# Layer norms of a two-layer vision tower: the reciprocal root moved to GpSimd, and shorter lags of the stages behind it

## The edit

`GpSimd` adds the epsilon to the variance and raises the sum to the power -0.5, for each tile in the blocks that end in 2 and 7, and for all 16 tiles at once behind the first mixture. The roots on ScalarE and the reciprocals on VectorE at these places are gone, as is the early root that fetched ScalarE's table ahead of the last attention. In the block that ends in 2 the lags of norm, turn, copy and gate fall by four steps; in the one that ends in 7 by one.

```diff
+        neg_half = sb("neg_half", [P, 1])
...
             def _(pool):
+                nc.gpsimd.memset(neg_half[:, :], -0.5)
...
                 for slot in range(2, RING):
                     nc.gpsimd.memset(v_slots[slot], 0.0).then_inc(v_clean, 1)
+                for t in range(NT):
+                    pool.wait_ge(ln2, 2 * t + 2)
+                    nc.gpsimd.tensor_scalar(sdevs[:, 0, t:t + 1], meanvars[:, t, 1:2], EPS, None, ALU.add).then_inc(sdev2, 1)
+                    pool.wait_ge(sdev2, t + 1)
+                    nc.gpsimd.tensor_tensor(sdevs[:, 1, t:t + 1], sdevs[:, 0, t:t + 1], neg_half[:, 0:1], ALU.pow)\
+                        .then_inc(inv2, 1)
...
-                unrolled(NT, [(gate, 13), (turn_x, 12), (project, 6), (turn_o, 5), (attend, 4), (turn_p, 2)])
+                unrolled(NT, [(gate, 9), (turn_x, 8), (project, 6), (turn_o, 5), (attend, 4), (turn_p, 2)])
...
-                def deviation(t):
-                    if t % GROUP != GROUP - 1:
-                        return
-                    act.wait_ge(ln2, 2 * t + 2)
-                    tiles = slice(t + 1 - GROUP, t + 1)
-                    nc.scalar.activation(sdevs[:, 0, tiles], meanvars[:, tiles, 1], ACT.Sqrt, bias=eps[:, 0:1])\
-                        .then_inc(sdev2, 1)
...
-                unrolled(NT, [(exponent, 1), (copy_x, 12), (deviation, 7), (keep_ot, 5), (keep_p, 3), (keep_o, 4)])
+                unrolled(NT, [(exponent, 1), (copy_x, 8), (keep_ot, 5), (keep_p, 3), (keep_o, 4)])
...
                 def norm(t):
-                    if t % GROUP == 0:
-                        dve.wait_ge(sdev2, t // GROUP + 1)
-                        nc.vector.reciprocal(sdevs[:, 1, t:t + GROUP], sdevs[:, 0, t:t + GROUP]).then_inc(inv2, 1)
-                        dve.wait_ge(inv2, t // GROUP + 1)
+                    dve.wait_ge(inv2, t + 1)
...
-                unrolled(NT, [(keep_gate, 13), (share, 2), (norm, 11), (residual, 6), (shift, 0)])
+                unrolled(NT, [(keep_gate, 9), (share, 2), (norm, 7), (residual, 6), (shift, 0)])
...
+                pool.wait_ge(ln3, 2 * NT)
+                nc.gpsimd.tensor_scalar(sdevs[:, 0, :], meanvars[:, :, 1], EPS, None, ALU.add).then_inc(sdev3, 1)
+                pool.wait_ge(sdev3, 1)
+                nc.gpsimd.tensor_tensor(sdevs[:, 1, :], sdevs[:, 0, :], neg_half[:, 0:1].broadcast_to([P, NT]), ALU.pow)\
+                    .then_inc(inv3, 1)
...
-                act.wait_ge(ln3, 2 * NT)
-                nc.scalar.activation(sdevs[:, 0, :], meanvars[:, :, 1], ACT.Sqrt, bias=eps[:, 0:1]).then_inc(sdev3, 1)
...
-                dve.wait_ge(sdev3, 1)
-                nc.vector.reciprocal(sdevs[:, 1, :], sdevs[:, 0, :]).then_inc(inv3, 1)
...
-                nc.scalar.activation(sdev[:, 0:1], eps[:, 0:1], ACT.Sqrt)
...
                 def norm(t):
-                    dve.wait_ge(sdev7, t + 1)
-                    nc.vector.reciprocal(sdevs[:, 1, t:t + 1], sdevs[:, 0, t:t + 1]).then_inc(inv7, 1)
                     dve.wait_ge(inv7, t + 1)
...
-                unrolled(NT, [(keep_gate, 8), (order, 8), (norm, 5), (residual, 3), (lower, 0)])
+                unrolled(NT, [(keep_gate, 7), (order, 7), (norm, 4), (residual, 3), (lower, 0)])
...
-                unrolled(NT, [(gate, 7), (turn_x, 6), (project, 3), (turn_o, 1)])
+                unrolled(NT, [(gate, 6), (turn_x, 5), (project, 3), (turn_o, 1)])
...
-                unrolled(NT, [(copy_x, 6), (deviation, 4), (keep_ot, 1), (lift, 0)])
+                unrolled(NT, [(copy_x, 5), (keep_ot, 1), (lift, 0)])
...
             def _(pool):
+                for t in range(NT):
+                    pool.wait_ge(ln7, 2 * t + 2)
+                    nc.gpsimd.tensor_scalar(sdevs[:, 0, t:t + 1], meanvars[:, t, 1:2], EPS, None, ALU.add).then_inc(sdev7, 1)
+                    pool.wait_ge(sdev7, t + 1)
+                    nc.gpsimd.tensor_tensor(sdevs[:, 1, t:t + 1], sdevs[:, 0, t:t + 1], neg_half[:, 0:1], ALU.pow)\
+                        .then_inc(inv7, 1)
```

More of the change, by code:

```diff
@@ L1794, in keep_ot @@
                         .then_inc(ot7, 1)
[L1796 to L1799, removed]
                 def copy_x(t):
```

## The program it belongs to

```python
def _layernorm(x, axis=-1, eps=1e-05):
    m = jnp.mean(x, axis=axis, keepdims=True)
    v = jnp.var(x, axis=axis, keepdims=True)
    return (x - m) / jnp.sqrt(v + eps)
...
    h = _L0_tok_ref(x, 16, L0_tok_proj_weight, L0_tok_proj_bias, L0_tok_pinv)
    h = h + _L0_attn_ref(_layernorm(h, axis=-1), ...)
    h = h + _L0_ffn_ref(_layernorm(h, axis=-1), ...)
    h = h + _L1_attn_ref(_layernorm(h, axis=-1), ...)
    h = h + _L1_ffn_ref(_layernorm(h, axis=-1), ...)
```

## Baseline

| | before |
|---|---|
| median of three runs | 780.01 us |
| the profiled execution's own time | 780.36 us |
| its span in the profile | 778.2 us |
| TensorE busy | 644.7 us, 83% |
| VectorE busy | 420.2 us, 54% |
| ScalarE busy | 268.2 us, 34% |
| GpSimd busy | 177.7 us, 23% |
| granted TensorE clock, mean | 0.843 of full |

### Its profile

How to read it: one execution, slowest core, us unless ns; L and a number is a source line. 1 busy time by engine, 2 the same in 40 slices (tenths; PEclk the granted TensorE clock), 3 DMA queues, 4 the chain that set the end, 5 groups by cost and what they waited for, 6 DMA issues and landing times. The chain is left out here.

```text
span 778.2 us, 14534 instructions
## 1 busy us (share of the span) xinstructions
PE 644.7 (83%) x4576; PEld 465.9 (60%) x4576; DVE 420.2 (54%) x1102; ACT 268.2 (34%) x653; POOL 177.7 (23%) x190
## 2 busy tenths in 40 slices
PE   6699996949988999999937522696699999999991
PEld 6689995947863555555523211474267777777771
DVE  0156664148737566464666897787644344444440
ACT  0123332416631111111127793652034444344340
POOL 3011211040003000000035252000235445554422
PEclk9799998558978999999975555555699999999997
DMA  9733221245002000000000042889112233222323
GB/s 288 145 95 101 80 77 20 47 116 75 7 1 32 2 1 1 1 0 1 0 0 1 6 49 25 189 232 315 34 38 45 49 49 49 44 45 48 49 21 96
DMA packets 93958, 48.12 MB, mean 62 GB/s; under 512 B 68037, under 2 KB 86630, under 8 KB 93862
## 3 DMA queue, kind: packets, MB, share of 16 engines
q1 hardware_dynamic: 80498, 33.52, 18.3%
q0 software_dynamic: 10048, 11.51, 8.6%
q10 hardware_dynamic: 3348, 2.28, 1.3%
HBM read 35.52 MB, written 13.31 MB: 63 GB/s over the span
## 5 line engine op out<-in xcount | busy, mean ns | idle before, releaser
L1861 POOL DMA_INDIRECT sums_of<-xn,token_i x39 | 61.8, 1584 | 100.0 <-ACT xn L1839 94.6
L1770 PE MATMUL bank<-weights,big 128*128 x468 | 82.7, 327 | 1.4 <-ACT big L1830 1.4
L1022 DVE SCALAR_TENSOR_TENSOR h<-bank,comb,h 128x192 f32<-128x192 f32 x144 | 50.2, 410 | 58.9 <-PE bank L938 58.9
L1770 PEld LDWEIGHTS bank<-weights,big 128*128 128x128 f32 x468 | 75.1, 190 | 2.2 <-issue 2.2
L925 PE MATMUL bank<-xnT,weights 128*128 128x512 f32 x144 | 69.9, 609 | 0.5 <-PEq L624 0.5
L966 ACT ACTIVATE qks<-bank 128x512 f32<-128x512 f32 x36 | 21.5, 597 | 133.8 <-PE bank L929 130.0
L938 PEld LDWEIGHTS bank<-weights,qks 128*128 128x128 f32 x288 | 47.0, 193 | 30.8 <-issue 16.3
L938 PE MATMUL bank<-weights,qks 128*128 128x192 f32 x288 | 57.7, 345 | 4.5 <-DVE qks L1013 3.8
L1745 PE MATMUL bank<-qks,big 128*128 x156 | 57.0, 488 | 0.8 <-ACT big L1816 0.6
L1854 POOL DMA_INDIRECT xnT<-x_rows,token_i x39 | 38.2, 980 | 72.5 <-DVE token_i L1620 60.9
L1830 ACT ACTIVATE big<-bank,b1c 128x128 f32<-128x128 f32 x117 | 34.4, 365 | 46.7 <-PE bank L1759 46.7
(11 more groups left out here) (292 smaller groups left out, 1196.5 us busy)
## 6 DMA issues: line engine op xcount, KB each, us to landing
xload<-in_x SPq DMA_DIRECT2D x16, 384.0 KB, 3.1
weights<-in_L_ffn_W SPq DMA_DIRECT2D x8, 576.0 KB, 7.3
big<-in_L_tok_proj_weight SPq DMA_DIRECT2D x4, 576.0 KB, 8.2
qks<-in_L_ffn_W SPq DMA_DIRECT2D x4, 576.0 KB, 5.8
qks<-in_L_ffn_W SPq DMA_DIRECT2D x12, 192.0 KB, 6.0
v_scratch<-vt POOLq DMA_DIRECT2D x32, 48.0 KB, 2.1
pos_scratch<-big SPq DMA_DIRECT2D x8, 192.0 KB, 1.9
xload<-pos_scratch SPq DMA_DIRECT2D x8, 192.0 KB, 2.9
```

The costliest lines, as they stand in the source:

```text
L1022: nc.vector.scalar_tensor_tensor(tile, bank[6 + k // 2][:, (k % 2) * E:(k % 2 + 1) * E], comb[:, ds(blk * TPB + k, 1), e:e + 1].rearrange( ...
L1770: mm = nc.tensor.matmul(bank[6 + u][:, 0:E], hiddenT[:, u, c * P:(c + 1) * P], w2_all[:, ds(expert, 1), c, :].rearrange("p a n -> p (a n)" ...
L1861: pool.indirect_dma_start(out=sums_of, out_offset=bass.IndirectOffsetOnAxis(ap=token_i[:, t:t + 1], axis=0), in_=xn[:, t % 2, :], in_offse ...
```

## Forecast, written ahead of the run

It took TensorE to bound the first attention's steady part, with a slow drain behind, and VectorE to be nearly full in the last attention. Sum: 780.0 - 4.5 - 1.0 = 774.5 us, range 770.5 to 778.5 us.

## Measured

The kernel now needs 1.4% more time.

The changed kernel takes 790.79 us (median of four runs, 790.07 to 792.03), and the kernel before took 780.0 us on the same chip (779.02 to 780.8). The ratio is 1.0141, with a 95% interval of 1.0127 to 1.0154: slower by 10.8 us, where 5.5 us less were forecast.

A forecast was written before the change was run, and what follows sets the result against it.

The forecast's parts named there:

- The root on 16 columns about breaks even: Behind the first mixture: moving the root on 16 columns to GpSimd would neither gain nor lose time.
- Two short instructions take 0.5 us from moments to norm, 1 us in all, and one step fewer gives 2 us: Last attention: GpSimd's answer takes 0.5 us, costing 1 us in all; one step fewer gives 2.0 us; gain 1.0 us.
- The first attention gains 4.5 us: First attention: a drain shorter by four steps, less work moved into the steady part, plus table loads gone, gains 4.5 us.
- 8.8 less 4.8: First attention: four steps fewer take 8.8 us off the drain; those tiles' turns and gates bring 4.8 us back.
- The 0.5 us for the table loads: First attention: table loads of 1.28 us leave ScalarE, which is not the bound; 0.5 us allowed as gain.
- A power over 1.5 us is the way to a slower kernel, 782 us: Both attentions: such a power makes VectorE wait 1 us more at 12 of 16 last-attention tiles; slower had chance 0.08.

## Afterwards

### Why the prediction was wrong

**The main cause of the slower kernel is the time that GpSimd needs between elementwise instructions and an all-reduce, and a GpSimd answer that VectorE asks for too soon.** Together with the slow power of 16 columns they cost 14.5 us behind the first mixture and the last attention: 5.0 us for the changeover and about 2.6 for the power behind the mixture, 4.6 for the short lag and 2.4, as far as the waits show, for the changeover in the last attention. The first attention earned 5.2 us against it.

**"The root on 16 columns about breaks even": this is the step that failed first.** The prediction put this term at nothing and gave no row for it. The stretch behind the first mixture grew by 7.2 us, from 98.2 to 105.4. The power took 2.95 us on GpSimd, where ScalarE's root and VectorE's reciprocal had taken 0.31 and 0.24 us. And the all-reduce behind it started 5.85 us after the power's end, though its operand was there 5.25 us before it started. With the root and the reciprocal put back there alone the kernel took 783.6 us (1.0051 of before, where the change took 1.0141). With the last attention's layer norm put back as well it took 773.9 us; one addition of a single column on GpSimd, read by nobody, ahead of the all-reduce then brought the gap back (6.23 us) and made it 779.6 us. So the changeover is shown to be a cost of its own. The power's share is read from the traces alone, about 2.6 us: the last moments came 3.6 us earlier than before, VectorE's product that needs the power only 0.9 us earlier.

The row that told of it was read and not understood. The rows shown before the change have GpSimd's 16 additions of 192 columns with 7.0 us idle ahead of them, put down to "issue". That was one gap of 6.98 us, with nothing to wait for; GpSimd's work before it was an all-reduce and then memsets. It cost nothing there, since the sums were first read at 500.9 us, 75 us later, and the prediction took the duration from that row and left the idle time. The Trainium skill, "GPSIMD Engine Reference", section "Instruction dispatch", says that the first call to freshly loaded code pays about 6 us with no instruction of its own in the profile; the gaps of 5.85 and 6.23 us agree with that in size, and they came although GpSimd had already run such an all-reduce some 130 us earlier. That code is loaded in these gaps isn't shown by the traces, only that the time passes when the kind of work changes.

**"Two short instructions take 0.5 us from moments to norm, 1 us in all, and one step fewer gives 2 us": wrong in the size of the answer, and in what it costs.** The 0.10 us that the prediction took for the smallest instruction were a memset's. The answer took 1.00 us (moments done at 512.80, norm at 513.80): 0.22 for the addition, 0.57 for the power, the rest between them. As the norm stands directly behind its own moments in VectorE's order, that closed a ring of 2.32 us a tile; four tiles took 10.57 in place of 9.20 us, and the saved step did not make up for it; what the step is worth by itself no run shows. The changeover from the all-reduce ahead of the block delayed the first tile as well: 8.14 us of GpSimd's time, 2.64 of it after the first moments were ready. The stretch grew by 7.3 us in place of shrinking by 1.0. With norm, turn and gate back at their old lags, and the power left on GpSimd, VectorE waited only for the first tile, and the kernel took 777.8 us where it took 783.6 with the short lags (the mixture's root put back in both).

**"The first attention gains 4.5 us": right in mechanism and about right in size.** Its block ended 5.2 us earlier. With only this part of the change the kernel took 773.9 us (0.9923 of before, 0.9891 to 0.9956), and with its old lags 778.5 us: 4.6 us for the four steps (5.9 us between the two traces), where the prediction had 8.8 less 4.8, or 4.0. The 0.5 us for the table loads compare with 0.6 us in the trace. GpSimd's answer was hidden in the steady part there, since VectorE has other work between moments and norm; only from the eleventh tile on did the norm wait for it, five times, 2.7 us in all and at most 0.95.

**"A power over 1.5 us is the way to a slower kernel, 782 us":** the kernel became slower without it, as the power of one column took 0.57 us. The 782 us don't come out of the prediction's own figures either: 12 waits of 1 us on 774.5 make 786.5. What counted was the distance in steps between moments and norm and the neighbouring all-reduce.

A smaller loss was not in the prediction. In the changed kernel the mixture took 1.6 us more from its start to its last moments. The windows show the 6 us that begin 12 us behind the start of the mixture's block, for the kernel before, the one after, and the one with only the first attention's part of the change. Behind the length stand the busy times of TensorE's matmuls, its weight loads, VectorE, ScalarE and GpSimd, then the granted clock (1.00 is the upper of its two levels), the DMA share and GB/s.

```profile
249.40:255.40 6.00, 6.00 (x22) 3.49 (x21) 3.03 (x9) 0.60 (x1) 0.00 (x0) 0.93 0.65 21
```

```profile
244.20:250.20 6.00, 6.00 (x17) 3.13 (x16) 1.97 (x5) 0.60 (x1) 0.00 (x0) 0.70 0.68 30
```

```profile
242.90:248.90 6.00, 6.00 (x22) 2.94 (x22) 3.07 (x8) 0.60 (x1) 0.00 (x0) 1.00 0.71 33
```

TensorE had been idle for 3.83 us before, for 4.34 us after and for 2.99 us in the third, ahead of the first down-projection; behind that, the clock was back at its upper level latest in the second. The third runs the same code up to there as the second, and its mixture took 160.9 us in place of 163.6. The seven kernels that were traced fall in one order: with a granted clock of 1.00, 0.93, 0.84, 0.72, 0.70, 0.69 and 0.68 in these 6 us, the mixture took 160.9, 162.0, 162.7, 163.5, 163.6, 163.7 and 163.7 us. So up to 2.7 us go with the moment at which the clock comes back, and they differ between executions of the same instructions; what sets that moment no run isolates. A comparison of single traces that lie across this point is good to about that much. It also means that part of the 9.7 us between the medians of 783.6 us (the mixture's part put back) and 773.9 us (the last attention's too) may be this, as the last attention's stretch differs by 7.0 us only.

### What to carry to other kernels

Before work is moved to GpSimd, look at what stands ahead of it and behind it there. Here an elementwise instruction and an all-reduce never came closer than about 6 us, and up to 9 in the other order, and 0.35 us of extra work cost 5 us because VectorE was waiting. Rows with "issue" as releaser are where it shows, also where they cost nothing yet. An answer from another engine has to be placed as many steps ahead as it takes; a lag shortened to the step right behind the producer turns a latency into the period of the pipeline. Shorter lags pay where the drain is slow and the steady part has other work between the two ends.

### What the runs showed of the hardware

- GpSimd's gap between an elementwise instruction and an all-reduce is 5.85 and 6.23 us. From an all-reduce to an elementwise one it is 7.88, 8.14 and 9.15 us where weights are being loaded all the while (DMA share over 1.0), and 6.98 us where memsets stand between them. The first order is shown by a run that adds one elementwise instruction; the other is read from traces only. An all-reduce followed by a memset has 1.06 us. In the changed kernel's last attention the gap had begun before the awaited moments were there: only 2.64 of the 8.14 us came after them.
- GpSimd's power costs 0.57 us for one column and 2.95 us for sixteen, so 0.16 us a column between these two sizes, some 50 times the 3 ns a column of an addition of 192.
- Seen from VectorE, a one-column addition and a one-column power on GpSimd are an answer of 1.00 us.
